# First loads in two parts, a new order of the first attention, one low rank product made earlier, and low parts held back

## The edit

The first three tiles of x, formerly loaded and normalized together, become two sets (tiles 0 and 1, and tile 2), and x and the projection weights are loaded in two parts each, in turn: x of tiles 0 and 1, weights of the first half, the rest of x, weights of the second half. q, k and v each get a semaphore of their own, the transposed x of the last set goes to other banks, and the small loads of ScalarE are issued later. Every engine's list for the first attention is written out in a new order; the matmuls of the first spin go from 29 to 23, and those between the halves of the weighing go from eight matmuls to one. The first pair of low rank products is made before the end of the attention and copied to SBUF by ScalarE, and the merge reads that copy. GpSimd's low parts 9 to 14 wait until VectorE has made the router's distance. The router's products and the moves of the last two tiles change places with steps of the feed-forward stage.

```diff
--- before.py
+++ after.py
@@ -330,7 +330,8 @@
 class AttentionA:
 
 
-    SETS = ((0, 3), (3, TILES))
+    SETS = ((0, 2), (2, 3), (3, TILES))
+    LOADS = ((0, 2), (2, TILES))
     PAIRS = HEADS // 2
     RING = 3
     PER_TILE = 3
...
+
+        bank = self.att_ps[c] if n == len(self.SETS) - 1 else self.misc_ps[c]
+        return bank[:, 0:(self.SETS[n][1] - self.SETS[n][0]) * P]
+
     def split_pieces(self, i):
 
         return range(i * self.PER_TILE, (i + 1) * self.PER_TILE)
...
             sp.dma_start(self.keep["x"][:, a:b, :], x_view[:, a:b, :]).then_inc(self.x_in[n], 16)
-        sp.dma_start(self.wa[:], io["wa"]).then_inc(self.wa_in, 16)
+            sp.dma_start(self.wa[:, n], io["wa"][:, n]).then_inc(self.wa_in[n], 16)
 
     def sp_move_meta(self):
 
...
+    def act_load_mask(self):
+        self.nc.scalar.dma_start(self.mask_st[:], self.io["mask_a"]).then_inc(self.mask_in, 16)
+
+    def act_load_small(self):
+        act, io = self.nc.scalar, self.io
         act.dma_start(self.wr_st[:], io["wr"]).then_inc(self.small_in, 16)
         act.dma_start(self.temp[:], io["temp"]).then_inc(self.small_in, 16)
...
+            act.copy(self.xT[:, c, a * P:b * P], self.xt_ps(n, c)).then_inc(self.xt_saved, 1)
 
     def act_router_weights(self):
         act = self.nc.scalar
...
         for s in range(2):
 
             out = self.k_exp[:].rearrange("p c h j -> p c (h j)")[:, s * PAIRS // 2:(s + 1) * PAIRS // 2]
             for h in range(2):
                 src = qkv_ps[:, s, HW:2 * HW].rearrange("p (c h d) -> p c h d", h=2, d=HD)[:, :, h]
-                act.copy(out[:, :, h * (GROUP + HD):h * (GROUP + HD) + HD], src)
+                ins = act.copy(out[:, :, h * (GROUP + HD):h * (GROUP + HD) + HD], src)
+        ins.then_inc(self.k_saved, 1)
         if i >= RING:
 
             act.wait_ge(self.o_ready, i - RING + 1)
...
+        dve.wait_ge(self.x_in[min(n, 1)], 16)
         for j in range(a, b):
             ins = dve.bn_stats(self.stats[:, j, :], self.keep["x"][:, j, :])
         ins.then_inc(self.stats_done, 1)
...
+        dve.wait_ge(self.q_saved, i + 1)
         if i >= 1:
 
             dve.wait_ge(self.s_ready, i)
         dve.transpose(self.qT[:], self.q_nat[:].rearrange("p s (c d) -> p (s c) d", d=GROUP))
+        dve.wait_ge(self.k_saved, i + 1)
         dve.transpose(self.kT[:].rearrange("p c h j -> p (c h) j"),
                       self.k_exp[:].rearrange("p c h j -> p (c h) j")).then_inc(self.qk_ready, 1)
 
...
-
-                pe.wait_ge(self.xt_saved, (n - 1) * DC + c + 1)
+            if n == 1:
+
+                pe.wait_ge(self.xt_saved, c + 1)
             for j in range(a, b):
-                ins = pe.transpose(self.misc_ps[c][:, (j - a) * P:(j - a + 1) * P], self.xn[:, j, c * P:(c + 1) * P],
+                ins = pe.transpose(self.xt_ps(n, c)[:, (j - a) * P:(j - a + 1) * P], self.xn[:, j, c * P:(c + 1) * P],
                                    self.keep["ident"][:])
             ins.then_inc(self.xt_ready, 1)
 
     def pe_project(self, i, s):
         pe = self.nc.tensor
-        if i == 1 and s == 0:
-
-            pe.wait_ge(self.xt_saved, len(self.SETS) * DC)
+        if i == 0:
+
+            pe.wait_ge(self.wa_in[s], 16)
+        if i <= 2 and s == 0:
+
+            pe.wait_ge(self.xt_saved, (i + 1) * DC)
+        if i == 2 and s == 0:
             pe.wait_ge(self.pad_set, 1)
         if i >= 2 and s == 0:
 
@@ -645,6 +664,7 @@
         pe = self.nc.tensor
         if half == 0:
             pe.wait_ge(self.pT_ready, i + 1)
+            pe.wait_ge(self.qkv_saved, i + 1)
             if i >= 2:
 
                 pe.wait_ge(self.y_ready, i - 1)
...
+        act = self.nc.scalar
+        act.wait_ge(self.low_ready, n + 1)
+        act.copy(self.product[:, n, :], self.banks[n][:]).then_inc(self.low_saved, 1)
+
     def dve_merge(self, m):
 
         dve, n = self.nc.vector, ORDER_OF_PIECES.index(m)
         at = self.stage[:, self.staged(n), :]
-        dve.wait_ge(self.low_ready, m + 1)
+        if m < DC:
+            dve.wait_ge(self.low_saved, m + 1)
+        else:
+            dve.wait_ge(self.low_ready, m + 1)
         if n % PER_LOAD == 0:
             dve.wait_ge(self.loaded[n // PER_LOAD], 16 * PER_LOAD)
-        dve.tensor_tensor(at, at, self.banks[m % DC][:], ALU.add).then_inc(self.low_added, 1)
+        src = self.product[:, m, :] if m < DC else self.banks[m % DC][:]
+        dve.tensor_tensor(at, at, src, ALU.add).then_inc(self.low_added, 1)
 
     def act_hi(self, n):
         act, p = self.nc.scalar, ORDER_OF_PIECES[n]
...
                         low.take("lowA", [DC * RANK, MERGED // DC, FF]), low.take("lowB", [DC * RANK, MERGED // DC, FF]),
+                        low.take("low_prod", [P, DC, DC * FF]),
                         [misc0, misc1], io)
         proj.later(later)
         at = AttentionB(nc, sem, keep, proj, later, Area(nc, m_at, m_to), Area(nc, b_at, b_to), (scores, pT, yT, late, qT))
...
@@ -1504,6 +1535,8 @@
                 x1.pool_scale(2)
                 a.pool_add_values(TILES - 2)
                 a.pool_add_values(TILES - 1)
+
+                pool.wait_ge(x1.dist_done, x1.base["dist_done"] + 1)
                 for n in range(9, 15):
                     pieces.pool_lo(n)
                 y1.pool_scale(0)
@@ -1549,31 +1582,48 @@
             def _(act):
                 a.act_load()
                 a.act_bias()
+                a.act_load_mask()
                 a.act_save_xT(0)
+                a.act_load_small()
                 a.act_save_xT(1)
                 a.act_save_qkv(0)
+                a.act_save_xT(2)
+                a.act_exps(0)
                 a.act_save_qkv(1)
+                pieces.act_hi(0)
+                pieces.act_hi(1)
+                a.act_exps(1)
+                a.act_save_qkv(2)
+                pieces.act_hi(2)
                 a.act_router_weights()
-                a.act_exps(0)
-                for i in range(TILES - 1):
-                    if i + 2 < TILES:
-                        a.act_save_qkv(i + 2)
-                        for n in a.split_pieces(i):
-                            pieces.act_hi(n)
-                    a.act_exps(i + 1)
+                pieces.act_hi(3)
+                pieces.act_hi(4)
+                a.act_save_qkv(3)
+                a.act_exps(2)
+                pieces.act_hi(5)
+                pieces.act_hi(6)
+                a.act_save_qkv(4)
+                pieces.act_hi(7)
+                pieces.act_hi(8)
+                a.act_exps(3)
+                pieces.act_save_product(0)
+                pieces.act_save_product(1)
+                a.act_exps(4)
+                pieces.act_hi(9)
+                pieces.act_hi(10)
+                pieces.act_hi(11)
                 x1.act_hi(0)
                 x1.act_hi(1)
-                for n in a.split_pieces(TILES - 2):
-                    pieces.act_hi(n)
 
                 for s in range(S):
                     e1.act_silu(0, s)
                     if s == 0:
                         x1.act_logits()
                     if s == 1:
-                        x1.act_tanh_logits()
                         x1.act_tanh_dist()
                     e1.act_hi(0, s)
+                    if s == 0:
+                        x1.act_tanh_logits()
                     if 3 <= s < 9:
                         pieces.act_hi(a.PIECES_A + s - 3)
                     if 9 <= s < 12:
@@ -1682,53 +1732,57 @@
             def _(dve):
                 a.dve_clear()
                 a.dve_statistics(0)
+                a.dve_normalize(0)
                 a.dve_bias_lo()
-                a.dve_normalize(0)
                 a.dve_statistics(1)
+                a.dve_statistics(2)
+                a.dve_masks()
                 a.dve_normalize(1)
-                a.dve_masks()
+                a.dve_normalize(2)
                 a.dve_transpose_qk(0)
                 a.dve_subtract_max(0)
                 a.dve_transpose_qk(1)
+                a.dve_transpose_p(0)
+                a.dve_subtract_max(1)
+                a.dve_transpose_qk(2)
+                a.dve_transpose_p(1)
                 a.dve_router_weights()
-                for i in range(TILES - 2):
-                    a.dve_transpose_p(i)
-                    if i >= 1:
-                        a.dve_normalize_values(i - 1)
-                    a.dve_subtract_max(i + 1)
-                    a.dve_transpose_qk(i + 2)
-                    if i >= 1:
-                        a.dve_add_values(i - 1)
-                    if i == 2:
-                        dve.wait_ge(a.meta_moved, 16)
-                        x1.dve_statistics(0)
-                        dve.wait_ge(a.low_added, i)
-                        dve.wait_ge(a.x_added, i)
-                        x1.dve_statistics(1)
-                a.dve_transpose_p(TILES - 2)
-                a.dve_normalize_values(TILES - 3)
-                a.dve_subtract_max(TILES - 1)
-                a.dve_add_values(TILES - 3)
```

(131 more changed lines are left out.)

## What the kernel has to compute

```python
def _s2_attn(x, Wq, bq, Wk, bk, Wv, bv):            # first attention, 16 heads of 16
    q = heads(x @ Wq.T + bq)
    k = heads(x @ Wk.T + bk)
    v = heads(x @ Wv.T + bv)
    q, k, v = (shift(q, -(gs // 2)), shift(k, -(gs // 2)), shift(v, -(gs // 2)))   # second half of the heads rolled by 16 tokens
    # groups of gs = 32 tokens
    scores = jnp.einsum('bhgqd,bhgkd->bhgqk', qg, kg) / np.sqrt(hd).astype(x.dtype)
    scores = jnp.where(causal, NEG, scores)
    attn = jax.nn.softmax(scores, axis=-1)
    out = jnp.einsum('bhgqk,bhgkd->bhgqd', attn, vg).reshape(B, H, N, hd)
    out = shift(out, gs // 2)
    return out.transpose(0, 2, 1, 3).reshape(B, N, C)

def _router_weights(x, Wr, temperature):            # E = 8 experts
    logits = jnp.einsum('btd,de->bte', x, Wr)
    inhibition = jax.nn.sigmoid(logits / temperature)
    in_zone = (inhibition >= GOLDEN_LOWER) & (inhibition <= GOLDEN_UPPER)
    distance = jnp.abs(inhibition - GOLDEN_CENTER)
    w = jnp.exp(-distance / 0.1) * in_zone.astype(x.dtype)
    ...                                             # top 2 by exp(-distance / 0.3) where no expert is in the zone
    return w / jnp.clip(w.sum(axis=-1, keepdims=True), 1e-08)

def _L0_ffn_ref(x, Wg, Wu, Wd, Ga, Gb, Ua, Ub, Da, Db, Wr, temperature):
    weights = _router_weights(x, Wr, temperature)
    gate = jnp.einsum('btd,edf->ebtf', x, Wg)       # D = 256, F = 256
    up = jnp.einsum('btd,edf->ebtf', x, Wu)
    gate = gate.at[:NL].add(jnp.einsum('btd,edr,erf->ebtf', x, Ga, Gb))   # NL = 2 experts have low rank (64) additions
    up = up.at[:NL].add(jnp.einsum('btd,edr,erf->ebtf', x, Ua, Ub))
    mid = jax.nn.silu(gate) * up
    out = jnp.einsum('ebtf,efd->ebtd', mid, Wd)
    out = out.at[:NL].add(jnp.einsum('ebtf,efr,erd->ebtd', mid[:NL], Da, Db))
    return jnp.einsum('bte,ebtd->btd', weights, out)

x = L0_attn_a_x                                     # 2 x 2048 x 256, f32
x = x + _L0_attn_a_ref(_layernorm(x, axis=-1), ...)
x = x + _L0_ffn_ref(_layernorm(x, axis=-1), ...)
x = x + _L0_attn_b_ref(_layernorm(x, axis=-1), ...) # windowed attention, 16 heads, 4 key heads, rotary positions
x = x + _L0_ffn_ref(_layernorm(x, axis=-1), ...)
return x
```

## The kernel as it stood

| what | value |
|---|---|
| time, median of 3 runs | 273.73 us (273.43 to 273.92) |
| the profiled execution: its own time | 273.27 us |
| span of its slowest core (core 2) | 271.4 us |
| spans of the 8 cores | 267.7 to 271.4 us |
| TensorE busy | 253.4 us, 93% of the span |
| VectorE busy | 180.6 us, 67% |
| ScalarE busy | 117.1 us, 43% |
| GpSimd busy | 82.0 us, 30% |

### Profiler output for the unedited kernel

How to read it: one execution, slowest core, us unless ns; L and a number is a source line. 1 busy time by engine, 2 the same in 40 slices (tenths; PEclk the granted TensorE clock), 3 DMA queues, 4 the chain that set the end, 5 groups by cost and what they waited for, 6 DMA issues and landing times. The chain is left out here.

```text
span 271.4 us, 7248 instructions; the slowest of 8 cores (267.7 to 271.4 us)
## 1 busy us (share of the span) xinstructions
PE 253.4 (93%) x2864; PEld 219.8 (81%) x2864; DVE 180.6 (67%) x455; ACT 117.1 (43%) x279; POOL 82.0 (30%) x125
## 2 busy tenths in 40 slices
PE   8799986997999999999999889999999999999993
PEld 3366654796999999998899556767899999999992
DVE  3627566468768657787664888978388657756653
ACT  3245440623344643343347647674633343333330
POOL 0503764060454750011364189836201000000000
PEclk9999999599999999999999999999999999999999
DMA  6992544015000020000003000100000000100001
GB/s 151 279 321 82 149 131 81 5 52 166 0 2 1 2 58 29 2 0 4 1 3 77 0 0 12 50 5 0 2 4 0 0 4 0 34 7 2 0 5 39
DMA packets 8730, 11.93 MB, mean 44 GB/s; under 512 B 1446, under 2 KB 4823, under 8 KB 8696
## 3 DMA queue, kind: packets, MB, share of 16 engines
q1 hardware_dynamic: 7932, 11.24, 14.5%
q10 hardware_dynamic: 764, 0.23, 0.5%
HBM read 10.00 MB, written 0.52 MB: 39 GB/s over the span
## 5 line engine op out<-in xcount | busy, mean ns | idle before, releaser
L837 ACT CAST f_mid_hi<-f_mid 128x256 fp32r<-128x256 f32 (+1 forms) x64 | 27.0, 423 | 63.2 <-DVE f_mid L847 63.2
L847 DVE TENSOR_TENSOR f_mid<-f_up,f_silu 128x256 f32<-128x256 f32 (+1 forms) x64 | 28.4, 444 | 32.6 <-ACT f_silu L829 22.3
L775 PE MATMUL f_out<-w_hi,f_mid_hi 128*128 128x256 f32 x144 | 41.4, 287 | 3.5 <-DVE f_mid_lo L853 3.3
L867 DVE SCALAR_TENSOR_TENSOR x<-f_out,w_fin,x 128x256 f32<-128x256 f32 x72 | 33.9, 481 | 15.3 <-PE f_out L775 12.9
L731 POOL TENSOR_TENSOR w_lo<-stage,w_hi 128x512 fp32r<-128x512 f32 x24 | 32.4, 1369 | 31.8 <-ACT w_hi L726 31.8
L775 PE MATMUL f_out<-w_lo,f_mid_hi 128*128 128x256 f32 x144 | 40.5, 281 | 0.0
L775 PE MATMUL f_out<-w_hi,f_mid_lo 128*128 128x256 f32 x144 | 40.4, 280 | 0.0
L829 ACT ACTIVATE f_silu<-f_gate 128x256 f32<-128x256 f32 (+1 forms) x64 | 25.6, 400 | 29.8 <-PE f_gate L775 29.7
L775 PEld LDWEIGHTS f_out<-w_hi,f_mid_hi 128*128 128x128 f32 x144 | 27.0, 188 | 4.8 <-issue 2.8
L853 DVE TENSOR_TENSOR f_mid_lo<-f_mid,f_mid_hi 128x256 fp32r<-128x256 f32 (+1 forms) x64 | 28.6, 446 | 1.1
L775 PEld LDWEIGHTS f_out<-w_hi,f_mid_lo 128*128 128x128 f32 x144 | 27.2, 189 | 0.0
(11 more groups left out here) (195 smaller groups left out, 599.7 us busy)
## 6 DMA issues: line engine op xcount, KB each, us to landing
stage<-in_pieces SPq DMA_DIRECT2D x24, 256.0 KB, 6.5
aa_wa<-in_wa SPq DMA_DIRECT2D x1, 768.0 KB, 8.7
out<-x SPq DMA_DIRECT2D x4, 128.0 KB, 1.7
x<-in_x SPq DMA_DIRECT2D x1, 384.0 KB, 4.8
lowA<-in_lowA SPq DMA_DIRECT2D x1, 384.0 KB, 10.7
lowB<-in_lowB SPq DMA_DIRECT2D x1, 384.0 KB, 11.9
pb_w<-in_wb SPq DMA_DIRECT2D x1, 384.0 KB, 3.3
at_vw<-pb_v SPq DMA_DIRECT2D x4, 96.0 KB, 2.2
```

The source lines that it names most:

```text
L775: ins = pe.matmul(out_ap, a, b, start=(n == 1), stop=(n == 3 * len(pairs)))
L837: act.copy(f.mid_hi[s % MIDS][:, cols], f.mid[s % 2][:, cols]).then_inc(f.hi_done, 1)
L847: dve.tensor_tensor(f.mid[s % 2][:, cols], f.up_ps[s % 2][:, cols], f.silu[s % 2][:, cols], ALU.mult).then_inc(f.mid_done, 1)
L867: ins = dve.scalar_tensor_tensor(xs, f.out_ps[half][:, k, :], w, xs, ALU.mult, ALU.add)
```

## A guess before measuring

TensorE's in-order list, from first projection to the first feed-forward stage's end, was taken to bound the span; 2.0 + 1.6 + 0.7 + 1.2 = 5.5 us, less 0.5 us unforeseen, gave 5.0 us gain: 268.7 us, range 265.8 to 271.8 us.

## On the chip

New time over old: 1.0082, so slower.

The changed kernel is slower. On the chip of the prediction it took 276.00 us (median of 4 runs, 275.51 to 276.76) beside 273.83 us for the kernel before, a ratio of 1.0082 with a 95% interval of 1.0057 to 1.0106. Run once more as it is on another chip, it took 275.40 us beside 273.70 us, ratio 1.0052 (1.0026 to 1.0079). The forecast was 268.7 us.

What follows compares the result with a forecast made beforehand.

Steps and rivals of the forecast that it cites:

- 1.2 us of gain for the hold: First feed-forward stage: holding back the weights' low parts and returning the logits earlier cuts TensorE's 1.94 us wait by 1.2 us.
- start 2.0: Kernel start: normalizing two tiles instead of three, with earlier data and half the weights first, gains 2.0 us.
- spins 2.1: In the attention: eight spin matmuls become one, and the seven removed cost some 2.1 us.
- clock 0.7: Attention's end: fewer gaps in TensorE's work avoid part of the low granted clock, a gain of 0.7 us.
- early low rank product: In the attention: the product takes about 1 us there and saves 1 us later where it stood.
- new waits: In the attention: new waits on VectorE between the scores and the weighing cost perhaps 0.5 us.
- The strongest way to the other side: TensorE's in-order list blocks on VectorE's chain, gaps lower the clock longer: 274.8 us; chance of over 0.2% slower 0.07.

## Looking back

### Why the prediction was wrong

The forecast was a gain of 5.0 us, to 268.7 us; the kernel became slower, 276.0 us beside 273.8 us (ratio 1.0082, on another chip 1.0052). Two things failed: the hold, counted as a gain, is a loss and turns the balance; and nothing arrived of what was to be gained ahead of the first gate product.

**The main cause of the slowdown is the hold of the low parts.** The change lets GpSimd make the low parts of the weights 9 to 14 only once VectorE has made the router's distance. With this one wait taken out, the changed kernel took 272.81 us and was no longer slower than the kernel before (ratio 0.9976, interval 0.9951 to 1.0000); with it, 1.0052 (1.0026 to 1.0079) and 1.0082 (1.0057 to 1.0106). So the hold costs 0.8 to 1.1%, 2 to 3 us, more than the whole loss. These ratios come from different chips. On the chip where the hold was taken out, four other variants of the changed kernel kept it, and had ratios of 1.0023 to 1.0050, 0.5% or more above 0.9976; and in the profiles the time from the first gate product to the end of the span is 216.4 us without the hold and 219.0 and 218.9 us with it, 2.5 us more. With the hold alone put into the kernel before, that kernel became slower too, by 0.27% (0.10 to 0.44%).

The step that failed is the one that counted 1.2 us of gain for the hold. The forecast counted 1.2 us less waiting for the low part of mid (the feed-forward layer's intermediate product, which the first down product reads), from the hold and from an earlier return of the router's logits. It priced the collision that the hold avoids (distance 1.23 us beside GpSimd) and not the one that it makes: behind the distance, whose end releases GpSimd, VectorE soon runs the ranks (the operations that rank the experts by distance), which have two SBUF inputs and are larger. In the changed kernel the distance fell to 0.18 us, and the two rank operations rose from 0.35 and 0.36 us to 1.03 and 1.34 us. The low part of mid stands behind them, and TensorE's first down product waited 2.37 us for it, 1.94 us before. Without the hold this wait was 0.71 us: the 1.2 us were there to be had, and the hold gave them away.

The hold was also not needed, as the rest of the change had already solved the problem. It leaves more time between GpSimd's last sum for the attention and the first operation of the distance, 4.1 us instead of 2.0 us: without the hold the three subtractions ran from 54.51 to 58.32 us and the distance began at 58.73 us, so that in that core neither the distance nor the ranks were slowed. The 1.66 us between waits of 0.71 and 2.37 us are the direct price of the hold, and they are what the two rank operations grew by, from 0.71 to 2.37 us together. Behind the long wait the granted clock was at its lower level (1.2 instead of 2.4 GHz) in four of eight cores of the changed kernel (three of eight before), and in none without the hold, and from the first down product to the end it took 207.6 us against 206.8 us. In the 10 us from 60 us on, TensorE was busy 7.63 us at a granted clock of 0.87 in the slowest core of the one, 9.30 us at 1.00 in that of the other. In the kernel before the hold costs less: there GpSimd and VectorE meet in any case, and it lengthened the wait only from 1.95 to 2.31 us.

What the GPSIMD Engine Reference of the Trainium skill says in its section Key points agrees: GpSimd shares its SBUF interfaces with VectorE, and contends with instructions of VectorE that have two SBUF inputs or run in a 2-port mode. In this case the operations with two SBUF inputs beside GpSimd went from 0.35 to 1.03 us and from 0.36 to 1.34 us, while the reduction of the ranks, with one input, took its 0.35 us beside GpSimd too (in the kernel before with the hold alone, at 61.26 us). The first operation of the distance, with one tensor input, was slowed too in the kernel before (0.92 us, 0.17 us without GpSimd); the trace doesn't show its mode.

The rows also show who waits for whom. Each slowed operation of VectorE ended just behind the GpSimd instruction that it fell on: in the kernel before at 59.68 and 60.94 us, GpSimd's instructions at 59.64 and 60.90 us; in the changed kernel the two rank operations at 63.51 and 64.89 us, GpSimd's at 63.29 and 64.67 us. Where VectorE came first, GpSimd was the one delayed: the low part of mid began at 57.98 us in the kernel before and kept its 0.50 us, and the subtraction that GpSimd began at 58.00 us took 1.64 us instead of 1.30 us.

**Without the hold the change still brought only 0.24% of the 1.8% forecast.** So the larger part of the missing time is not the hold's. It lies ahead of the first gate product: the forecast's terms up to there (start 2.0, spins 2.1, clock 0.7, less 1 for the early low rank product and 0.5 for new waits) put that product 3.3 us earlier, and it came 2.8 to 3.1 us later (1.6 us in the profile without the hold, where the program up to there is the same). The terms:

- The start, 2.0 us expected. The first projection did begin 2.0 us earlier (9.4 us, mean of the cores; 11.4 before), but the third began at 14.4 us against 14.6 us. The prediction followed the loads of x and of the weights and left out that the mask's load was now issued behind ScalarE's bias copies, while VectorE's wait for it stood ahead of normalizing the other tiles: 1.56 us of wait in the mean, a part of which it would have spent waiting for GpSimd's scale factors. With that load issued early the third projection began at 13.7 us and the ratio was 1.0023 (1.0005 to 1.0042). But kernels with the late mask and the same start began it at 13.8 to 14.4 us, so the mask explains 0.1 to 0.7 us. The rest of what was lost between the first and the third projection is not priced by a run; in the slowest core TensorE also waited 0.50 us for the second half of the weights.
- The spins, 2.1 us expected. They were not on the list for nothing. Taken out of the kernel before, they left its time where it was (0.9985, 0.9962 to 1.0008) and lowered its mean granted clock from 0.988 to 0.976; put back into the changed kernel, they raised it from 0.979 to 0.989 and again left the time (1.0050). Over the runs of one kernel, 0.01 of a core's mean clock goes with 1.8 to 2.2 us of its span (248 spans of the kernel before, 88 of the changed one); in the kernel before without the spins only with 0.3 us, so this is no fixed price. The term of the clock, 0.7 us of gain for fewer gaps, had the wrong sign: the mean clock fell from 0.988 to 0.979.
- The low rank product, taken as 1 us in front and 1 us back. This held roughly: put back alone, the first gate product came 0.5 to 2.0 us earlier and the rest of the span was 1.2 to 1.3 us longer. But the product was issued at the lower clock, 2.08 us for eight matmuls, and ScalarE's exponential of tile 4, ready to start at 46.14 us, came behind its copies at 49.87 us. With the exponential ahead of the copies the ratio was 1.0028 (1.0002 to 1.0055), which may be a part of the loss and isn't told apart from noise.
- The strongest way to the other side that the prediction named, gaps behind VectorE's chain and a low clock for longer, with 274.8 us, describes what the trace shows at the attention's end (mean clock 0.974, 0.991 before). It came true as a symptom, and its time of 274.8 us is near the measured 275.4 and 276.0 us by luck. As the cause of the slowdown the low clock is refuted by three runs: the kernel before without its spins had it too (0.976) and was no slower; with the spins put back the changed kernel lost it (0.989) and was no faster; and without the hold the changed kernel kept it (0.980) and was no longer slower than the kernel before.

What stays open: with the whole end of the attention put back to the old order, and the hold gone as well, the ratio was 1.0027 (1.0000 to 1.0053), not better than the new order without the hold. There the first gate product came at 49.8 us, 49.9 before, although the first projection began 2.3 us earlier and three of the eight spin matmuls were gone. Why the gain of that start and middle doesn't arrive isn't known. Also, in the profiled executions the kernel without the hold is 1.2 to 1.5 us ahead at the first gate product, where its edit doesn't act yet; so of the difference between single profiles only the part behind that point (2.5 us) was read as the hold's, and the price of 2 to 3 us rests on it and on the timed runs.

### What to carry to other kernels

When work of one engine is held back until an operation of another is over, look at what that other engine does next: a release is a start signal, and it aims the held work at whatever follows. First ask whether the new order still has the collision. A gain at the head of a pipeline has to be followed to the third or fourth step, through every small load whose place in a queue moved. Two profiles of one kernel can differ by more than the effect that is looked for (here 1.5 us at the first gate product): take several kernels that share the stretch before a difference is read from it. Idle matmuls were paid with time here and gave clock; neither taking them out nor adding them is a gain until it is timed.

### What the runs showed of the hardware that was not expected

TensorE stood still in the middle of groups of matmuls, at the same instruction in every core that shows it, with nothing that it waited for in the trace. In the changed kernel's core 4:

```profile
36.48 0.91 PE L642 MATMUL a_qkv<-aa_wa,aa_xT 128*128 128x384 f32 x2 [0.84 <-issue]
```

The next stop came before the last eight matmuls of a weighing, at 41.84 us, after 2.34 us; between the two lie 254 matmuls and weight loads. A third, of 1.17 us at 46.46 us, came after 253 more. Such stops sum up to some 2.9 us a core in the changed kernel (3.3 us when it ran again) and 2.3 us before (mean of the cores, from the fourth projection to the first gate product). Runtime: NRT & Kernel Launch of the Trainium skill, section Instruction fetch mechanics, says that an engine's instructions are refilled in blocks of 256 through a DMA queue. The distances agree with this, and so does the page of the profile: its DMA queue marked "instruction" moved 23 packets, 0.38 MB in all, and TensorE's 2851 matmuls and 2851 weight loads are 22.3 times 256. The same section of the Trainium skill calls the cost of crossing a block mostly hidden; here, where 64 matmuls with their loads take 0.73 us, a stop was 0.5 to 2.3 us. That fetching is the reason was not tested by a run of its own.
